# A vision tower on one core: class-row products in narrow fp32 pieces, packed router products, and a new order at the entries of three layers

### What does this kernel compute?

```python
h = tokenizer(x);  h = concat([cls_tok, h], axis=1)
h = h + scan_attention(layernorm(h))
h = h + ffn0(layernorm(h))          # 8 experts of 256, top 2, shared hidden 512
h = h + gla(layernorm(h))           # gated linear attention, 16 heads of 32
h = h + ffn1(layernorm(h))          # 8 experts of 352, top 2, shared hidden 1408

def gla(x):
    k = sigmoid(x @ Wk.T);  q = silu(x @ Wq.T) * SCALE;  gf = log_sigmoid(-k)
    o  = gated_recurrence(q, k, x, gf)
    go = o @ Wog.T + x @ Wig.T
    return rms_norm(o) * g_weight * go * sigmoid(go)

def ffn(x):
    scores = x @ gate_w.T                       # then top 2 of 8
    shared = (silu(x @ sw_gate) * (x @ sw_up)) @ sw_down
    return routed + shared * sigmoid(x @ shared_gate_w)
```

### What was edited?

Four things change. In ffn0 ScalarE norms the odd tiles. In both feed-forward layers the router's high and low weights lie side by side, so that one product serves both, and the two halves are added where the scores are read. The class tile is projected down in fp32 from raw weights, one product for each quarter of the columns on its own 32 columns of the array, and added up in a 128 by 128 tile until the last block. In the gated attention the class rows' two projections go the same way from fp32 weights, without the split; the work ahead of the loop is put in another order, the spread of the class attention goes in four pieces, and GpSimd takes one product.

```diff
     def vector(v):                                    # feed-forward layer
+            c.put(v.scalar_tensor_tensor(out=nmr, in0=norm.mv[:, :, 0], scalar=-1.0, in1=norm.rstd, op0=ALU.mult, op1=ALU.mult))
...
         def ready(t):
-            if made is None:
+            if made is None and t % 2 == 0:
                 norm.apply(v, xn, hb, t).then_inc(xr, 1)
...
-        c.put(v.tensor_copy(lg[:, 0:NB, :], s3[:, 0:NB, 0:NE]))
+        c.put(v.tensor_reduce(lg[:, 0:NB, :], both[:, 0:NB, 0:NE], AX.X, ALU.add))
...
+                if t == NB and not is_last(b):
+                    if is_first(b):
+                        v.tensor_copy(cls_acc, ps[:, ADDED[t % 3], 0:P]).then_inc(acc, 1)
+                    else:
+                        v.wait_ge(acc, b * T)
+                        v.tensor_tensor(cls_acc, ps[:, ADDED[t % 3], 0:P], cls_acc, ALU.add).then_inc(acc, 1)
+                    continue
...
+        def ready(t):                                 # on ScalarE
+            if made is None and t % 2 and t < T:
+                s.activation(xn[:, t, :], hb[:, t, :], ACT.Identity, bias=nmr[:, t:t + 1], scale=norm.rstd[:, t:t + 1]).then_inc(xr_odd, 1)
...
         def scores(q):
-            split_products(ps[0:NE + 1, score_bank(q), 0:w], lambda k, p: wrs[p][:, k, :], lambda k, p: xT[p][:, k, cols], KD).then_inc(scp, 1)
+            for k in range(KD):
+                for p in range(2):
+                    mm = t.matmul(ps[0:SCW, score_bank(q), 0:w], w_both[:, k].rearrange("p y e -> p (y e)"), xT[p][:, k, cols], start=(k == 0 and p == 0), stop=(k == KD - 1 and p == 1))
...
+    cls_groups = [(slice(32 * q, 32 * q + 32), slice(P * q, P * q + P)) for q in range(4)]
         def down(b, u, m, tile):
+            if tile == NB and not is_last(b):
+                for rows, cols in cls_groups:
+                    mm = t.matmul(ps[rows, ADDED[tile % 3], 0:P], sil[:, (u + m) % 2, j * P:j * P + 32], wd_raw[:, u, cols], start=True, stop=True)
+                mm.then_inc(dn, 1)
+                return
             split_products(ps[0:rows, ADDED[tile % 3], :], lambda k, p: unit_hid(u, m, p)[:, j * P:j * P + rows],
                            lambda k, p: whl[:, u, p, SGW:], 1).then_inc(dn, 1)
...
         def shared_raw(b, u):                         # on the load queue
+            if not (isinstance(b, int) and b < 2):
+                sp.wait_ge(dn, (b - 1) * T)
+            sp.dma_start(wd_raw[:, u], d[name + "_sh_down"][b]).then_inc(w_in, 16)
...
+        def cls_rows_by(w, bank, stop):               # gated attention
+            for k in range(KD):
+                for rows, cols in cls_parts:
+                    mm = t.matmul(ps[rows, bank, 0:P], xg16[:, k, :], w[:, k, cols], start=(k == 0), stop=(stop and k == KD - 1))
+            return mm
...
-        turn(0)
         turn(1)
-        xw_of(0)
-        gate_x(0)
+        cls_rows_by(wog, XW_BANK, True).then_inc(xwp, 1)
+        t.wait_ge(bnd, 4 * NG)
+        cls_rows_by(wig, G_BANKS[0], False)
+        turn(2)
         xw_of(1)
         gate_x(1)
+        attend()
         attend_cls()
         cls_scores()
-        attend()
...
+        masked(0)
         cls_masked()
-        masked(0)
-        cls_attention()
+        masked(2)
+        cls_attention_low()
+        cls_attention(0)
+        masked(3)
+        masked(1)
         for q in range(1, NG):
-            masked(q)
+            cls_attention(q)
```

More of the change, by code:

```diff
@@ L611, in scan_layer @@
     assert a.at <= TOK_WORDS
-    xr, xa, turned, tev = sem("scan_xn_by_vector"), sem("scan_xn_by_scalar"), sem("scan_turned"), sem("scan_xnT_ready")
+    xr, xa, turned, tev = sem("scan_xn_by_vector"), g.xn_by_scalar, sem("scan_turned"), sem("scan_xnT_ready")
     BY_SCALAR = [t for t in range(T) if t % 2]
@@ L923, in ffn_layer @@
     SGW = KD * 2 * SF
+    b = Arena(g.low, CLS_AT)
+    wd_raw, cls_acc, cls_sum = b.take(2, D), b.take(P), b.take(D)
+    cls_groups = [(slice(32 * q, 32 * q + 32), slice(P * q, P * q + P)) for q in range(4)]
     if not split_w:
@@ L929, in ffn_layer @@
     xnL = r.take(KD, NTOK)
-    wrh, wrl = r.take(KD, NE + 1), r.take(KD, NE + 1)
+    w_both = r.take(KD, 2, NE + 1)
+    wrh, wrl = w_both[:, :, 0], w_both[:, :, 1]
     r.at = g.scratch_at - KD * NTOK
@@ L1079, in sync @@
         sp.dma_start(slots, d["spare_slots"].bitcast(U32)).then_inc(zs, 16)
-        sp.wait_ge(xr, T)
+        if made is None:
+            sp.wait_ge(xr, (T + 1) // 2)
+            sp.wait_ge(xr_odd, X0 + T // 2)
+        else:
+            sp.wait_ge(xr, T)
         sp.dma_start(xd_rows[1:SEQ], xn[:, 0:NB, :]).then_inc(xs, 16)
@@ L1116, in steps @@
                     if c == MIDDLE - 1 and not last:
-                        more(e + FIRST + 2)
-            with sp.Fori(0, NE - 1) as e:
-                steps(e, False)
+                        more(e + FIRST + 2, u)
+            with sp.Fori(0, (NE - 1) // 2) as i:
+                for k in range(2):
+                    steps(2 * i + k, k, False)
+            steps(NE - 2, 0, False)
             slots_in()
-            steps(NE - 1, True)
+            steps(NE - 1, 1, True)
             for x in range(SLOTS):
                 sp.wait_ge(part_st[x], S0[x] + 16 * NE * CHUNKS // SLOTS)
+            sp.wait_ge(acc, (NSH - 1) * T + 1)
             load_parts(sp, 0)
@@ L1130, in sync @@
                 load_expert(sp, e, e_in[0])
-            more(2)
-            with sp.Fori(3, NSH) as b:
-                more(b)
+            for b in range(2, NSH):
+                more(b, b % 2)
             slots_in()
@@ L1220, in vector @@
             norm.solve(v)
+            c = norm.chain(v)
+            c.put(v.scalar_tensor_tensor(out=nmr, in0=norm.mv[:, :, 0], scalar=-1.0, in1=norm.rstd, op0=ALU.mult, op1=ALU.mult))
+            norm.closed(c)
+            solved.append(norm.count)
         def lo(t, u):
@@ L1245, in quarter @@
                 v.tensor_tensor(wrl, wr, wrh, ALU.subtract).then_inc(wrr, 1)
[L1247 to L1251, removed]
+        for q in range(NQ - 1):
+            quarter(q)
         ready(NB - 1)
@@ L1392, in block @@
                     adds(b - 1, m, unit_tiles(m, what == "late"))
+                    if is_last(b) and what == "late":
+                        cls_added()
                 if is_first(b) and (what, m) in ROUTING:
@@ L1404, in adds, with cls_added @@
                                        in1=hb[0:rows, t, :], op0=ALU.mult, op1=ALU.add).then_inc(acc, 1)
+        def cls_added():
+            c = norm.chain(v)
+            v.wait_ge(acc, (NSH - 1) * T)
+            for rows, cols in cls_groups:
+                c.put(v.tensor_copy(cls_sum[0:NB, cols], cls_acc[rows.start:rows.start + NB]))
+            c.wait()
+            c.link(v.scalar_tensor_tensor(out=hb[0:NB, NB, :], in0=cls_sum[0:NB], scalar=sg[0:NB, NB:T], in1=hb[0:NB, NB, :], op0=ALU.mult, op1=ALU.add))
+            norm.closed(c)
         blocks(v, block)
@@ L1547, in split @@
             s.activation(whl[:, u, 0], wraw, ACT.Copy).then_inc(whr, 1)
+        if made is None:
+            s.wait_ge(norm.sem, solved[0])
+        ready(1)
+        ready(3)
         def quarter(q):
@@ L1552, in quarter @@
                 turn(4 * q + j, j)
+                ready(4 * q + j + 4)
             if is_first(q):
@@ L1555, in quarter @@
                 s.activation(wrh, wr, ACT.Copy).then_inc(wrr, 1)
-        looped(s, NQ, quarter)
+        for q in range(NQ):
+            quarter(q)
         turn(NB, 0)
@@ L1853, in gla_layer @@
     TB1, CLS_BANK, QK_BANKS = (0, 1, 2), 3, (4, 5, 6, 7)
-    TB2, XW_BANK, AT_BANKS, ACC_BANK, O_BANKS, G_BANKS = (0, 1), 2, (4, 3, 0, 1), 5, (4, 5), (6, 7)
+    TB2, XW_BANK, AT_BANKS, ACC_BANK, O_BANKS, G_BANKS = (0, 1), 2, (4, 3, 5, 1), 0, (4, 5), (6, 7)
+    MASK_ORDER = (0, 2, 3, 1)
+    masks_for = (lambda q: 2 + MASK_ORDER.index(q))
+    cls_parts = [(slice(KH * q, KH * q + NB), slice(P * q, P * q + P)) for q in range(NG)]
     C3_ALL = 8
@@ L1940, in vector @@
         v.sem_inc(kbr, 1)
+        low_part(2)
+        cls_xw()
         def cls_masked():
-            v.wait_ge(ap, 1)
+            v.wait_ge(ap, 2)
             diag = ident[0:NB, 0:NB].rearrange("p (q b) -> p q b", b=NG)
@@ L1947, in masked, with cls_attention_low, cls_attention @@
         def masked(q):
-            v.wait_ge(ap, 2)
+            v.wait_ge(ap, 1)
             v.tensor_tensor(scores_of[:, NG * q:NG * q + NG, :], ps[:, AT_BANKS[q], :].rearrange("p (b n) -> p b n", b=NG), bc(mask.unsqueeze(1), 1, NG), ALU.mult).then_inc(atr, 1)
-        def cls_attention():
+        def cls_attention_low():
             v.wait_ge(atcr, 1)
             v.tensor_tensor(accF[2 * KH:ROWS3], ps[2 * KH:ROWS3, ACC_BANK, :], accF[2 * KH:ROWS3], ALU.subtract).then_inc(atcr, 1)
+        def cls_attention(q):
             v.wait_ge(atcr, 2)
-            spread = bc(accF[0:ROWS3].rearrange("p (b n) -> p b n", b=NG).unsqueeze(1), 1, NG)
```

(80 more changed lines are left out.)

77 lines of the change are left out of this document (46 added, 31 removed).

### What did one profiled run look like?

The page is one execution under the profiler, slowest core; times in us unless marked ns, Lnnn a source line. Parts: engine busy times, 40 slices in busy tenths (PEclk is TensorE's granted clock), DMA queues, the critical chain, the costliest instruction groups (busy, mean ns, idle before and its releaser), DMA issues.

```text
span 1522.6 us, 22469 instructions
## 1 busy us (share of the span) xinstructions
PE 1350.3 (89%) x6725; PEld 1043.7 (69%) x6726; DVE 819.2 (54%) x1691; ACT 380.9 (25%) x750; POOL 472.1 (31%) x342
## 2 busy tenths in 40 slices
PE   0448859999999999489998999999999999999997
PEld 0445338887444444246775788888888889899996
DVE  8967997555222222844668755555555543333332
ACT  3215042211111111332223212323232212222221
POOL 0634330541344443001211046433333112443332
PEclk9988969999999999699999999999999999999999
DMA  4690017004955544400001315666566579777443
GB/s 97 137 176 3 1 44 269 23 16 139 371 102 92 90 89 63 138 23 0 1 0 59 130 31 181 220 217 218 201 214 206 212 294 359 197 198 195 72 74 42
DMA packets 80469, 197.66 MB, mean 130 GB/s; under 512 B 12129, under 2 KB 23265, under 8 KB 76897
## 3 DMA queue, kind: packets, MB, share of 16 engines
q1 hardware_dynamic: 60304, 154.79, 30.9%
q0 software_dynamic: 20096, 42.02, 14.9%
HBM read 112.24 MB, written 81.02 MB: 127 GB/s over the span
## 4 chain that ended last, share of the span: by engine, by line
PE 78%; DVE 11%; issue 3%; DMA 3%; ACT 2%; SPq 1%; POOLq 1%; POOL 0%; DVEq 0%; ACTq 0%
PE ps L1636 26%; PE ps L1696 19%; PE ps L1758 9%; PE ps L2166 6%; PE ps L1784 5%; PE ps L574 2%; PE ps L1726 2%; DMA tokens<-sb 2%; PE ps L1772 1%; PE ps L2135 1%; DVE held L514 1%; PE ps L815 1%; PE ps L880 1%; PE ps L881 1%; DVE held L1403 1%
## 5 line engine op out<-in xcount | busy, mean ns | idle before, releaser
L1696 PE MATMUL ps<-moe_rounded 128*128 128x384 f32 (+2 forms) x1800 | 374.8, 351 | 0.0
L1696 PEld LDWEIGHTS ps<-moe_rounded 128*128 128x128 f32 x1800 | 326.4, 188 | 33.1
L1403 DVE SCALAR_TENSOR_TENSOR held<-ps,moe_scratch,held 128x512 f32<-128x512 f32 (+1 forms) x255 | 187.5, 747 | 181.0 <-PE ps L1636 180.8
L1636 PE MATMUL ps<-moe_expert_parts,moe_rows_parts 128*128 (+1 forms) x1320 | 258.2, 349 | 2.5 <-DVE moe_rows_parts L1427 1.5
L1636 PE MATMUL ps<-moe_rounded 128*128 128x512 f32 (+3 forms) x885 | 242.0, 394 | 11.8 <-DVE moe_rounded L1385 9.7
L1636 PEld LDWEIGHTS ps<-moe_expert_parts,moe_rows_parts 128*128 128x128 f32 (+1 forms) x1320 | 219.6, 190 | 15.6 <-issue 3.3
L1636 PEld LDWEIGHTS ps<-moe_rounded 128*128 128x128 f32 (+2 forms) x885 | 146.8, 171 | 50.4 <-DVE moe_rounded L1385 12.0
L1413 DVE TENSOR_TENSOR moe_scratch<-moe_scratch,ps 128x256 f32<-128x256 f32 (+1 forms) x80 | 37.7, 471 | 238.4 <-ACT moe_scratch L1618 238.4
L1758 PE MATMUL ps<-moe_experts,moe_scratch 128*128 x320 | 144.2, 593 | 0.6 <-issue 0.6
L1507 POOL TENSOR_TENSOR moe_split_parts<-moe_scratch,moe_split_parts 128x704 fp32r<-128x704 f32 (+2 forms) x48 | 88.6, 1851 | 172.9 <-ACT moe_split_parts L1600 172.9
L1491 POOL DMA_INDIRECT slot_tokens<-moe_scratch x68 | 73.5, 1081 | 172.3 <-DVE held L1403 165.5
(11 more groups left out here) (315 smaller groups left out, 1643.5 us busy)
## 6 DMA issues: line engine op xcount, KB each, us to landing
moe_expert_parts<-expert_parts SPq DMA_DIRECT2D x8, 3840.0 KB, 13.3
expert_parts<-moe_split_parts SPq DMA_DIRECT2D x32, 704.0 KB, 3.7
moe_scratch<-in_ffn_gate_up SPq DMA_DIRECT2D x32, 352.0 KB, 4.9
xn_rows<-moe_xn SPq DMA_DIRECT2D x2, 4096.0 KB, 12.9
moe_experts<-in_ffn_gate_up SPq DMA_DIRECT2D x8, 1024.0 KB, 11.5
expert_parts<-moe_split_parts SPq DMA_DIRECT2D x8, 1024.0 KB, 4.7
moe_scratch<-in_ffn_sh_gate_up SPq DMA_DIRECT2D x15, 512.0 KB, 3.4
tokens<-sb SPq DMA_DIRECT2D x32, 128.0 KB, 5.1
```

Source lines behind the costliest of these rows:

```text
L1403: v.scalar_tensor_tensor(out=hb[0:rows, t, :], in0=ps[0:rows, ADDED[t % 3], :], scalar=sg[0:rows, t:t + 1], in1=hb[0:rows, t, :], op0=ALU. ...
L1636: mm = t.matmul(out, lhs(k, x), rhs(k, y), start=(k == 0 and i == 0), stop=(k == ks - 1 and i == 2))
L1696: mm = t.matmul(unit_banks(u, m)[j], weights(k, x, j), xT[y][:, k, unit_cols(m)], start=(k == 0 and i == 0), stop=(k == KD - 1 and i == 2))
```

### How fast was the old version?

| | before |
|---|---|
| time, median of three runs | 1525.79 us (1524.63 to 1526.15) |
| the profiled execution's own time | 1524.35 us |
| its span | 1522.6 us |
| TensorE matmul busy (PE) | 1350.3 us, 89% |
| TensorE weight load busy (PEld, beside PE) | 1043.7 us, 69% |
| VectorE busy (DVE) | 819.2 us, 54% |
| GpSimd busy (POOL) | 472.1 us, 31% |
| ScalarE busy (ACT) | 380.9 us, 25% |

### Did it help?

New time over old: 0.9887, so faster.

| | before | after |
|---|---|---|
| time, median | 1525.21 us (1523.2 to 1526.15, 4 runs) | 1506.83 us (1505.48 to 1511.44, 4 runs) |
| the profiled execution's own time | 1524.35 us | 1505.75 us |
| its span | 1522.6 us | 1504.0 us |
| PE busy | 1350.3 us, 89% | 1330.3 us, 88% |
| DVE busy | 819.2 us, 54% | 812.9 us, 54% |

The time after is 0.9887 of the time before, 95% interval 0.9862 to 0.9911: 18.4 us less. The prediction was 1506 us.

What follows compares the result with a forecast made beforehand. TensorE was taken to bound the kernel almost everywhere, waiting in turn for VectorE and ScalarE at the feed-forward and attention entries. 3.7 + 3.3 + 9 + 5 is 21 us, about 20 kept: 1506 us, range 1498 to 1514.

Steps and rivals of the forecast that it cites:

- four terms: Savings at the first feed-forward entry 3.7 us, the second 3.3 us, the gated attention 9 us, the class tile 5 us.
- the fourth: Shared blocks: narrow fp32 products replace three class-tile products of 0.70 us; 3.5 to 7.7 us over 13 blocks, 5 taken.
- the attention: Gated attention ahead of its loop: fewer TensorE products, earlier attention products and an earlier start behind them, 9 us in sum.
- The first half: Gated attention: half of 48 products become 32 narrow ones, so the attention products end some 5 us earlier.
- The second half: Gated attention: spread in four pieces and third tile turned beforehand let products start soon after the masks, another 4 us.
- The scores: Router, both feed-forward entries: eight products instead of twelve, 0.92 us less per full set; 3.7 us and 3.3 us.
- The class tile of the shared experts: Shared blocks: four fp32 products of 128 columns take at most 0.43 us in a row, 0.11 side by side; 5 us.
- case for a slower kernel: Narrow products drain TensorE over 1 us in each of 13 blocks and attention's order lowers its clock: about 1532 us, chance 0.04.

Runs made afterwards that it cites:

- the first run: The changed kernel with all of the change, first measurement against the kernel before: 1506.83 us, ratio 0.9887.
- the second run: The changed kernel measured again with no edit, against the kernel before: 1508.68 us, ratio 0.9899.

### Why was the prediction right in its time and wrong in one of its terms?

The prediction was 1506 us, the time 1506.83 us and, measured again, 1508.68 us. Three of its four terms held; the fourth gave nothing, and in the first run its place was taken by time in stretches that the change does not touch. That the first time came within 1 us of the forecast is therefore partly luck.

**The main cause is the attention.** The prediction took 9 us for its entry, 5 for an earlier start of the attention products and 4 for an earlier start behind them. With the attention of before put back and everything else as in the new kernel, it took 1517.7 us, against 1506.83 and 1508.68 us of the whole change, and the stretch from the first turns to the loop took 68.34 us instead of 58.64 or 60.09. So it gave 8 to 10 us. The first half had its size: the attention products started 43.7 to 43.8 us after the first turns in the two runs, against 49.5 us before, 5.8 us earlier. The second half had it in the first run, where the loop followed 3.7 us sooner behind their start; in the second run it was 2.2 us. Which of its causes gave that (the spread in four pieces, the order of the masks, the tile turned beforehand) was not tried one by one.

The prediction told the first half by TensorE's freed products, with VectorE's keys ready about then, and this is what the trace shows: 32 narrow products in 1.94 us stand where 24 wide ones took 5.72 us, TensorE is done 43.4 us after the first turns (the prediction had 44.3), and the keys come 0.4 us behind. The shorter chain of VectorE and the order were as necessary as the work taken away. With the narrow class products kept, and only VectorE's chain and the order ahead of the attention products put back, these started 4.2 us later and the kernel took 1513.57 us, 4.9 us more than the new kernel measured beside it. Freed of 24 products, TensorE waited 1.45 us for VectorE there. Some 2.8 us of VectorE's chain had to go from ahead of the start as well: twelve small copies (1.5 us), a product that went to GpSimd (0.6 us) and a low part, which is the second half of a value split in two for accuracy (0.7 us); and so had the class rows' products of the attention scores (1.3 us). The reverse, VectorE's shorter chain with the wide class products, was not run; before the change these ended 48.4 us after the first turns, so by an estimate from the two traces it could have given about 1 us.

The margin is narrow. In three runs with the new attention the 24 products that were left ran partly at 1.2 GHz, in 7.3 us instead of 5.7; then TensorE and not VectorE came last, and the attention products started 45.2 to 45.5 us after the first turns.

**The scores** were priced at 0.92 us for each full set, 3.7 us at the entry of the first feed-forward layer, together with ScalarE's norms, and 3.3 us at the second. Measured: 4.3 to 4.5 us and 2.8 us. With a third product put back into the scores the first entry took 23.16 us instead of 19.13 to 19.38, the second stretch 145.74 us instead of 142.9 us. ScalarE's half of the norms is needed for this: with the norms on VectorE alone, 1.6 to 1.9 us came back, as a low part and a norm take VectorE 1.05 us per tile, 4.2 us for four, where TensorE needs 3.6 us. The two don't add up: each, undone alone, gives back most or much of the same 4.4 us.

**The class tile of the shared experts** is the step that failed. The prediction counted 5 us over 13 blocks, from 3.5 if the four narrow products run in a row to 7.7 if side by side. It gave nothing (13 blocks gained 0.12 us each, 1.6 us, and two hand-overs took back 0.85 us each, 1.7 us): blocks 2 to 4 of the first layer took 105.96 us instead of 105.33, and blocks 2 to 11 of the second 348.5 to 348.7 us, against 348.3 before and 348.85 in the run with this part alone undone. Three things went into that:

- The fp32 product was priced at half. The price of 0.43 us for 512 columns was read from a row of four records in 1.73 us, but that projection has two products, so each fp32 product is two records and takes 0.86 us. (The 52 narrow products of the 13 blocks are 104 records.) Four of 128 columns would take 0.86 us in a row, more than the 0.70 us of the three that they replace; 0.22 us side by side, which would still have given 6.2 us over 13 blocks. So this error alone did not undo the term. The Trainium skill, FP8 and Floating Point Precision, section TensorE Precision Notes, says that true fp32 takes four passes through the array; the trace agrees, with 0.86 us against 0.23 us for the fast product of the same width, 3.7 times.
- They do run side by side, but the price left out the passage between the two kinds of product. With one of the four left in each block, the place from its start to the next product took 0.34 us, with all four 0.36 us, and blocks 2 to 10 of the second layer took 310.81 us against 310.94. This is 0.14 us over the 0.22 us. The products around them lose 0.09 us ahead and 0.13 us behind. From the first of three ordinary products to the end of the sixteen that follow the narrow ones, it is 4.07 us instead of 4.19: 0.12 us per block, not the 0.39 us that 5 us over 13 blocks need. Whether the other type or the column groups make the passage dear was not tried. The Trainium skill, TensorEngine Tiling (Array Packing), section Theoretical Speedup, gives up to four times for a dimension of at most 32; the equal time of one and four products agrees, but three wide products of 0.23 us had left little to speed up.
- The hand-over costs as much as all that gains. In the last block of each layer VectorE gathers the class sum in four copies (0.96 us on its timeline, 0.75 us for the product behind them) ahead of the low part that TensorE waits for: 37.56 us instead of 36.71 in the second layer. The prediction put this at nothing.

The prediction's case for a slower kernel, over 1 us lost in each block to the passage and a lower clock in the attention, did not come: the passage costs 0.36 us (0.14 in its place, 0.22 around it), and from the first turns to the loop of the attention the granted clock was 0.85 in the first run and 0.80 in the second, against 0.80 before.

**What made up for it.** The stretches that the change bears on became 14.3 us shorter in the first run and 13.9 us in the second: 4.5 and 4.3 at the first entry, 9.5 and 8.0 at the attention, 2.8 and 2.9 at the second entry, less 2.5 and 1.3 net that came back in the shared blocks and their start. In the first run 1.3 of that was at the first shared block of the second layer, at a granted clock of 0.55 where before it was 0.70. The prediction had 20 us. Another 4.2 us of the first run are stretches whose instructions, but for one of 0.18 us, were not touched: 1.5 us ahead of the first norm of the first feed-forward layer, and 2.7 us at the last routed experts, whose start ran at a granted clock of 1.00 instead of 0.82 to 0.84. In the other runs of the changed kernels these two stretches took 208.1 to 209.4 us and 289.0 to 291.7 us with the same instructions, against 208.06 and 292.02 us before. They differ by as much without any change; that the change has no part in them is argued from this, not shown. In the second run the first of them was 1.2 us longer than before and the last 3.0 us shorter, and the whole was 15.3 us less than before. A time near the forecast does not show that its terms were right.

### What carries over to other kernels?

Where two engines arrive almost together, taking work off one gives what the other leaves; take the wait from both, and look also at what stands ahead of the release without being needed for it. Price a product of another kind from rows whose number of products is known from the code, not from the number of records. Where few and short products replace fewer long ones, compare the whole stretch from the product ahead to the product behind, as the change of kind can cost as much as is saved. The same narrow products paid where 32 in a row replaced 24 wide ones (1.94 us instead of 5.72), and not where four at a time replaced three.

### What did the runs show of the hardware?

- Narrow fp32 products on four column groups: one held TensorE 0.34 us, four 0.36 us. Placed among wide fp32r products they cost about 0.2 us more in the products ahead and behind. In a row of 32 in the attention, four of them took 0.24 us (1.94 us for all).
- The granted clock differs between runs of one kernel in the same stretch. The attention's stretch took 58.64 us in one run of the kernel after and 60.09 us in the next, 59.9 us in a third run with the same attention, and 61.6 to 61.9 us in three more. In these three, 24 products ahead of the attention products took 7.3 us at a granted clock of 0.76, against 5.7 us at 1.00 in the others. What decides this was not tried.
- A late start can cost twice. In all seven profiled runs with the new attention the clock fell to 1.2 GHz 47.0 to 48.6 us after the first turns; in the kernel after, TensorE had been busy 6.75 us of the 9.00 us from 658 to 667 us ahead of that, and all of the time from 666.75 to 670.53 us. Attention products that started 43.8 us after the first turns took 3.77 us at 2.4 GHz (1.00). With VectorE's chain of before, where TensorE had been busy 8.25 of the 10.00 us ahead, they started at 47.9 us and took 6.76 us at a granted clock of 0.52, nearly all at 1.2 GHz. Why the clock falls there was not tried.
